# Projection pieces cut in halves, output products added before normalising, and a shorter inverse square root

### What does this kernel compute?

```python
def quat_norm(q, eps=1e-06):
    r, i, j, k = jnp.split(q, 4, axis=-1)
    n = jnp.sqrt(r * r + i * i + j * j + k * k + eps)
    return jnp.concatenate([r / n, i / n, j / n, k / n], axis=-1)
...
q = quat_norm(quat_linear(x, qW, qb))
k = quat_norm(quat_linear(x, kW, kb))
v = quat_linear(x, vW, vb)
scores = jnp.einsum('bthd,bshd->bhts', q_, k_) * scale      # + a constant
attn = jax.nn.softmax(scores, axis=-1)
out = jnp.einsum('bhts,bshd->bthd', attn, v_).reshape(B, T, D)
return quat_linear(out, oW, ob)
...
x = _layernorm(x + _L0_attn_ref(x, ...), axis=-1)
x = _layernorm(x + _L0_ffn_ref(x, ...), axis=-1)
```

### What does the change do?

The "qk a", "qk b" and "v" pieces are each made in two halves (`part` 0 and 1, two of the four quaternion components each), with one unfilled slot between the halves; the second half of "out 1" moves from slot 11 to 12, and the first from 9 to 10. VectorE adds the output product between the inverse norms and the normalising, not after the normalising. The inverse square root has two refining rounds with other constants, and one product more in the second, in place of three rounds: ten steps instead of twelve.

```diff
--- before.py
+++ after.py
@@ -48,7 +48,8 @@
 XS = 256.0
 
 
-RSQRT = ("x", "half", "y0", "u1", "v1", "y1", "u2", "v2", "y2", "u3", "v3", "y3")
+RSQRT = ("x", "half", "y0", "u1", "v1", "y1", "u2", "v2", "p2", "y2")
+SEED, FIRST, SHRINK = float(0x5f1ffff9), 2.38924456, 0.703952253
 
 
 def rsqrt(dve, V, S, rnd, last, y, x, u, eps, scale):
@@ -57,18 +58,22 @@
         ins.then_inc(S.sem, 1)
     I32 = mybir.dt.int32
     S.wait(dve, rnd, last)
-    step(V.tensor_scalar(u, x, eps, scale, ALU.add, ALU.mult))
+    step(V.tensor_scalar(u, x, eps, scale * (8.0 / (3.0 * SHRINK)) ** 2, ALU.add, ALU.mult))
     S.wait(dve, rnd, "x")
     step(V.tensor_scalar(y.bitcast(I32), u.bitcast(I32), 1, None, ALU.logical_shift_right))
     S.wait(dve, rnd, "half")
-    step(V.tensor_scalar(y.bitcast(I32), y.bitcast(I32), -1.0, float(0x5f3759df), ALU.mult, ALU.add))
-    for n in (1, 2, 3):
+    step(V.tensor_scalar(y.bitcast(I32), y.bitcast(I32), -1.0, SEED, ALU.mult, ALU.add))
+    for n, shrink in ((1, 1.0), (2, SHRINK * SHRINK)):
         S.wait(dve, rnd, f"y{n - 1}")
         step(V.tensor_tensor(x, y, y, ALU.mult))
         S.wait(dve, rnd, f"u{n}")
-        step(V.scalar_tensor_tensor(out=x, in0=x, scalar=-0.5, in1=u, op0=ALU.mult, op1=ALU.mult))
+        step(V.scalar_tensor_tensor(out=x, in0=x, scalar=-shrink, in1=u, op0=ALU.mult, op1=ALU.mult))
         S.wait(dve, rnd, f"v{n}")
-        step(V.scalar_tensor_tensor(out=y, in0=x, scalar=1.5, in1=y, op0=ALU.add, op1=ALU.mult))
+        if n == 1:
+            step(V.scalar_tensor_tensor(out=y, in0=x, scalar=FIRST, in1=y, op0=ALU.add, op1=ALU.mult))
+    step(V.scalar_tensor_tensor(out=x, in0=x, scalar=10.0 / 3.0, in1=x, op0=ALU.add, op1=ALU.mult))
+    S.wait(dve, rnd, "p2")
+    step(V.scalar_tensor_tensor(out=y, in0=x, scalar=5.0, in1=y, op0=ALU.add, op1=ALU.mult))
 
 
 class Steps:
@@ -223,8 +228,8 @@
         NOG = len(OGROUPS)
 
 
-        PIECES = {1: "qk a", 3: "out 0", 5: "out 0", 7: "qk b", 9: "out 1", 11: "out 1", 13: "v"}
-        PART = {3: 0, 5: 1, 9: 0, 11: 1}
+        PIECES = {0: "qk a", 2: "qk a", 3: "out 0", 5: "out 0", 7: "qk b", 9: "qk b", 10: "out 1", 12: "out 1", 13: "v", 15: "v"}
+        PART = {0: 0, 2: 1, 3: 0, 5: 1, 7: 0, 9: 1, 10: 0, 12: 1, 13: 0, 15: 1}
 
         @block.sync
         def _(sp):
@@ -627,12 +632,12 @@
                         take_qk(u, k, hg % 2)
                         squares(u)
                         inverse_norms(u)
-                        normalise(u, k, 16 * (g + 4))
                     if two:
                         if hg == 2 and k == 0:
                             dve.wait_ge(y_biased, b * ST + ST)
                         add_proj(n, po, two[k])
                     if prep:
+                        normalise(u, k, 16 * (g + 4))
                         low_parts(u, k)
                     if k == 0:
                         scale_next()
```

### Where does the old version spend its time?

One profiled execution on the slowest core, in us unless ns is written; L12 is line 12 of the kernel. 1 busy time (PEld: TensorE's weight loads), 2 busy tenths in 40 slices (PEclk: granted clock), 3 DMA queues, 4 the chain that ended last, 5 costly groups with the idle time before them and its releaser, 6 DMA issues. The chain is left out here.

```text
span 3997.4 us, 86064 instructions
## 1 busy us (share of the span) xinstructions
PE 3724.8 (93%) x28186; PEld 1678.3 (42%) x28314; DVE 3180.4 (80%) x8405; ACT 2499.8 (63%) x3000; POOL 695.3 (17%) x1459
## 2 busy tenths in 40 slices
PE   2799999999999999999999679999999999999998
PEld 1233333223233233233322246666666666666665
DVE  8678878878888888788874378888888888888887
ACT  0699989899899899899999533333333333333332
POOL 3232333233233323332331000000000000000000
PEclk7899999999999999999999889999999999999999
DMA  3333333333333333333331210000000000000000
GB/s 76 69 67 67 67 78 78 68 67 78 72 63 78 73 76 61 75 78 69 65 75 38 57 27 19 21 21 21 21 21 21 21 21 21 21 21 16 21 21 16
DMA packets 498022, 195.10 MB, mean 49 GB/s; under 512 B 412752, under 2 KB 497376, under 8 KB 497632
## 3 DMA queue, kind: packets, MB, share of 16 engines
q1 hardware_dynamic: 490544, 187.49, 20.8%
q10 hardware_dynamic: 7088, 3.02, 0.3%
HBM read 56.25 MB, written 33.55 MB: 22 GB/s over the span
## 5 line engine op out<-in xcount | busy, mean ns | idle before, releaser
L409 ACT ACTIVATE prob<-psS 128x1024 f32<-128x1024 f32 x2048 | 1950.4, 1025 | 293.8 <-PE psS L704 279.3
L716 PE MATMUL psO<-prob,v_stat 128*32 128x512 f32 x8192 | 1095.8, 607 | 3.9 <-ACT prob L409 2.5
L1010 ACT ACTIVATE sig<-psG,unscale 128x512 f32<-128x512 f32 x384 | 263.9, 687 | 1099.2 <-PE psG L1294 1099.2
L704 PE MATMUL psS<-qk 64*128 64x512 f16 x4096 | 766.3, 386 | 119.8 <-ACT prob L409 35.3
L704 PEld LDWEIGHTS psS<-qk 64*128 64x128 f16 x4096 | 195.8, 93 | 1206.8 <-ACT prob L409 992.6
L1294 PE MATMUL psG<-xT,w_f 128*128 128x512 f16 x2304 | 561.3, 380 | 18.1 <-DVE w_f L1061 17.9
L1314 PE MATMUL psD<-w_f,hid 128*128 128x256 f16 x4608 | 565.6, 273 | 7.0 <-DVE hid L1072 0.3
L1294 PE MATMUL psU<-xT,w_f 128*128 128x512 f16 x2304 | 561.2, 380 | 0.0
L1314 PEld LDWEIGHTS psD<-w_f,hid 128*128 128x128 f16 x4608 | 450.7, 98 | 128.7 <-DVE hid L1072 0.6
L1161 DVE SCALAR_TENSOR_TENSOR sig<-psG,unscale,sig 128x512 f32<-128x512 f32 x384 | 286.6, 746 | 208.5 <-ACT sig L1010 199.8
L1294 PEld LDWEIGHTS psU<-xT,w_f 128*128 128x128 f16 x2304 | 225.8, 98 | 272.8 <-issue 1.7
(11 more groups left out here) (179 smaller groups left out, 3450.0 us busy)
## 6 DMA issues: line engine op xcount, KB each, us to landing
x_tile<-in_L_attn_x SPq DMA_DIRECT2D x64, 256.0 KB, 3.1
y<-in_L_attn_x SPq DMA_DIRECT2D x16, 1024.0 KB, 6.9
x<-y SPq DMA_DIRECT2D x16, 1024.0 KB, 4.3
xb<-x SPq DMA_DIRECT2D x32, 512.0 KB, 3.8
out<-yb SPq DMA_DIRECT2D x32, 512.0 KB, 2.9
qk<-parts SPq DMA_TRANSPOSE x128, 4.5
xT<-x_parts SPq DMA_TRANSPOSE x64, 3.7
w_f<-in_L_ffn_gate_w SPq DMA_DIRECT2D x2, 512.0 KB, 13.3
```

Of the source, the lines that this page charges most:

```text
L409: nc.scalar.activation(prob[:, n % 8, :], psS[:, n % 2, :], ACT.Exp, scale=DH ** -0.5 / (QS * QS)).then_inc(exp_done, 1)
L704: mm = pe.matmul(psS[:, n % 2, 512 * e:512 * e + 512], qk[r, par, 1, pair, P * s:P * s + P], qk[r, par, 0, pair, 512 * h:512 * h + 512], s ...
L716: mm = pe.matmul(psO[32 * j:32 * j + 32, h, :], vstat[:, s, j].rearrange("p a d -> p (a d)"), prob[:, (4 * s + 2 * h + j // 2) % 8, 512 * ...
L1010: nc.scalar.activation(sig[:, c % 2, :], psG[:, c % 2, :], ACT.Sigmoid, scale=unscale[:, 0:1]).then_inc(sig_done, 1)
```

### How fast was the old version?

| | |
|---|---|
| time, median of three | 3996.0 us |
| the profiled execution's own time | 3999.08 us |
| its span in the profile | 3997.4 us |
| TensorE busy | 3724.8 us (93%) |
| VectorE busy | 3180.4 us (80%) |
| ScalarE busy | 2499.8 us (63%) |
| exponentials (L409) | 2048, 1950.4 us busy, 293.8 us idle before them, 279.3 of it ended by score products |

### What happened to the run time?

New time over old: 0.986, so faster.

The changed kernel took 3935.5 us (median of four, 3932.8 to 3951.7) where the kernel before took 3995.7 us: 60 us less by the medians. The ratio, taken over all executions, is 0.986, 95% interval 0.984 to 0.987, so 1.4% faster. The profiled execution of the changed kernel took 3951.7 us, the slowest of its four, so the trace shows only 47.5 us of the 60 (spans of 3997.4 and 3949.9 us).

What follows compares the result with a forecast made beforehand. In attention, ScalarE's exponentials (30.5 us per head group) and TensorE's products (31.0) nearly balance. Per batch 6.4 us gained less 3.5 leaves 2.9, x 15 = 43 us, plus about 5 from the shorter root: 3950 us, range 3912 to 3990.

Steps and rivals of the forecast that it cites:

- The main cause: Attention head groups: halved projection pieces mostly absorb ScalarE's idle gaps, 33.0 to 31.4 us per group, 6.4 us gained per batch.
- the prologue: Eight first tiles: the shorter inverse square root gives about 5 us.
- two steps of 0.3 us: Second qk tile in attention: ready two slots later, less two steps of 0.3 us.
- The give-back: Attention, per batch: 3.5 us charged for the later second qk tile and for the statistics ahead of v.
- the turned q and k tile: Start of next batch: last copy about 29.5 us into last group, turned copy 4.5 later, some 2.5 us late.
- The other 1 us of the charge: Third head group of a batch: statistics ahead of v cost about 1 us.
- the feed-forward stage: Stage outside the attention: expected to stay as it was, no gain.
- The feared slow side: Every next head group: VectorE, getting v only in slot 15, delays it over 2 us; about 4020 us; slower, chance 0.09.

### Why the prediction held, and which of its steps did not

**The main cause was foreseen.** Of the 47.5 us that the trace gained, 31.9 lie in the attention, and they come from the cut of the projection pieces. The other 15.6 us, ahead of and behind the attention, come from the shorter inverse square root: with the long one put back, 15.3 us of them were lost. A whole projection piece of 24 products (1.47 us) left ScalarE idle for 0.79 us behind it, three times per head group; halves of 12 products (0.82 us) leave gaps of 0.24 to 0.36 us. A head group shrank from 33.14 to 31.54 us (means of the third group of a batch), against 33.0 and 31.4 in the prediction. With the pieces put back whole, and the rest of the change kept, the kernel took 4000.0 us and the group 33.09 us. All the gain inside the head groups thus needs the cut.

**The step that was missing: what the halves need.** The prediction credited the gain in the head groups to the halves, with no condition on when VectorE empties the shared PSUM tile. It gave the shorter inverse square root about 5 us in the prologue and two steps of 0.3 us on the second q and k tile, and the new place of the add nothing. In the kernel before, with halves alone, the time was 4061.4 us, 1.6% slower, and the third group took 34.37 us. The first half of v, in slot 13, waits until VectorE has added the second output product out of the shared PSUM tile; the second q and k piece now ends two slots later, and VectorE reaches the add after its inverse norms and the normalising. TensorE waited 120.8 us in 58 head groups, 2.1 us each. With the new order alone beside the halves it waited 40.8 us (0.7 us per group, 3983.2 us in all), with the shorter root alone 40.9 us (3958.1 us in all), with both 0.6 us (3935.5 us). The two parts are what makes the halves pay, and VectorE has next to no slack left. In one third group of the changed kernel its add ends at 1137.92 us, and the piece that needs it starts at 1137.98:

```profile
1137.24 0.68 DVE L573 TENSOR_TENSOR y<-y,pr 128x512 f32<-128x512 f32 x1
...
1137.98 0.83 PE L680 MATMUL pr<-wqkv,xT 64*128 64x256 f16 x12
```

**The give-back was of about the right size and in the wrong place.** The prediction charged 3.5 us per batch, 2.5 of it for the turned q and k tile coming late at the start of the next batch. TensorE waited 4.2 us for that tile in the whole steady attention, 2.0 of it once. The term was mis-sized: VectorE's last copy for it ended 27.1 us into the fourth group (1035.55 less 1008.41), not 29.5. In the kernel before it had ended 26.9 us into its group, not 27.5, as the group's first exponential starts at 1030.70 and not at 1030.17; so it came 0.2 us later, where 2 were expected. The time was regained by the sum of squares (L510), which had been slowed to a mean of 1313 ns before and takes 437 ns (L515) now: it ran beside GpSimd's splitting of x for 0.92 us on average before and for 0.03 us now (the squares ahead of it went from 1007 to 1176 ns). The other 1 us of the charge, for the statistics ahead of v in the third group, did not show: that group reached 31.54 us. What did give time back is GpSimd: it stages the values of the second group behind a bias add that waits for the residual tile y. In one batch of the kernel before, the bias adds ended at 1103.3 us, 2.4 us into a second group that began at 1100.96, just in time:

```profile
1097.58 5.74 POOL L383 TENSOR_TENSOR y<-y,bo 128x256 f32<-128x256 f32 x8 [10.07 <-DMA y<-in_L_attn_x]
```

In the changed kernel the groups are shorter and y is asked for 23.5 us into the first group instead of 22.8 (means of batches 1 to 14). TensorE's waits for the staged values (us in total, times, longest), before and changed:

```profile
PE psO L716 <- POOL v_stat L371: 1.4, 2, 1.0
PE psO L721 <- POOL v_stat L376: 31.2, 13, 3.5
```

The second group takes 35.63 us, 4.1 more than the third, where it was 0.3 more. With y loaded first it took 31.50 us, which shows the cause; that kernel still took 3955.1 us, since the bias adds then slowed VectorE in the first group, by 4.5 us.

**The sum.** Per batch 2.9 us net were expected and 2.2 measured (134.28 to 132.11); the prologue gave 5.9 us for an expected 5. The prediction let the feed-forward stage stay, and there it missed: from the last exponential to the end it took 1729.5 instead of 1739.2 us. The four kernels with the shorter root need 1729 to 1731 us there, the four with the long one 1739 to 1740, so the gain is the root's. The stage repeats sixteen times, and a repeat takes 102.65 us instead of 103.26. In the changed kernel with the long root put back, whose records are complete here, it takes 103.26 us too, and the difference lies just ahead of one group of products (psC), for which TensorE waits until VectorE has made `hid`. These products in a stretch of the feed-forward stage (2330 to 3940 us) of the kernel before and of the changed kernel, columns as on the page:

```profile
L1304 PE MATMUL psC<-cT,pick 128*128 128x512 bf16 x124 | 47.3, 382 | 4.0 <-DVE hid L1176 4.0
L1309 PE MATMUL psC<-cT,pick 128*128 128x512 bf16 x249 | 94.4, 379 | 0.4 <-DVE hid L1181 0.4
```

Over the whole stage this idle time is 4.8 to 4.9 us in the four kernels with the long root and 0.4 us in the other four. (Half of these products' records are missing from the trace before, so the total from the last exponential is the firmer number.)

**How far it was luck.** The trace gained 47.5 us where the sum of the prediction came to 48, but its terms did not come out so well. The attention gave 31.9 us where 43 were expected, and the 9.7 us of the feed-forward stage, which the prediction put at nothing, made up for nearly all of that.

**The feared slow side did not come.** It was that VectorE, getting v only in slot 15, would hold up the next group by over 2 us. TensorE's idle time ahead of projection products that was ended by the taking of v was 7.2 us in the whole changed kernel, against 11.1 before, and all of it, in both, lies in the first 140 us. From 140 to 2200 us no projection product waited for it.

Open: the unprofiled executions of the changed kernel were 13 to 19 us faster than the profiled one. Their mean granted clock was 0.975 to 0.976, and 0.973 in the profiled one, but no trace shows where they gained.

### What carries over to other kernels?

In this kernel, spreading one engine's work more finely paid only where the engine that empties the shared buffer still came in time; look for the add or copy that frees the buffer, and move it ahead of work that nobody waits for. When all groups get shorter, an engine that was just in time (here GpSimd behind a load) becomes the limit, so compare its finishing time with the new period. Starting the load earlier is not free: the work that it releases may fall on a neighbour's chain.

### What did the runs show of the hardware?

Beside GpSimd's adds, VectorE's small steps fell nearly to the pace of these adds. With y loaded first in the changed kernel, eight bias adds took 6.34 us, 0.79 each, and the VectorE steps beside them took 0.64 to 0.72 us instead of 0.23 to 0.29. The Trainium skill, on the page "SBUF — State Buffer", section "Who interferes with whom", says that a VectorE instruction with two SBUF inputs contends with a GpSimd instruction that reads SBUF, and that the port pair over which they contend is an exclusive lock. The trace agrees for the two-input steps (0.29 to 0.70 us). Steps with one input slowed as well, from 0.23 to 0.64 us.

In the changed kernel a stall cost more than its length, since TensorE was slow behind it. The rows below are of three stretches: ahead of, behind and well past the stall at 1079 to 1082 us. They give the stretch, its length, the busy time (and instructions) of TensorE's products and weight loads, VectorE, ScalarE and GpSimd, then the granted clock, the DMA share and GB/s:

```profile
1072.00:1076.00 4.00, 4.00 (x44) 1.20 (x36) 1.29 (x6) 3.75 (x5) 0.39 (x1) 1.00 1.10 238
1082.00:1086.00 4.00, 4.00 (x28) 1.26 (x26) 0.81 (x2) 1.45 (x2) 1.96 (x13) 0.57 0.00 0
1088.00:1092.00 4.00, 3.93 (x36) 1.00 (x28) 3.01 (x10) 3.89 (x6) 0.00 (x0) 1.00 0.03 6
```

TensorE had been idle for 2.48 us ahead of its value product. In the stretch behind, its granted clock was 0.57 of the full one, mostly the lower level of 1.2 GHz, and a half piece took 1.49 us where it takes 0.82. From 140 to 2200 us the granted clock was 1.00 in the kernel before and 0.98 in the changed kernel. The Trainium skill, on the page "TensorE: Matmul & The Clock Gate", Part 1, gives 1.2 GHz as the level of an idle array and 2.4 GHz as that of a busy one. The trace agrees: the durations here are nearly twice as long.
